# Moving the first weight pair's two high halves to VectorE and ScalarE, with a new order for the opening

## The diff under test

Only the lists of steps change. `whi.0.1` goes from ScalarE to VectorE (first thing after the bias), `whi.0.2` from GpSimd to ScalarE; GpSimd makes no high half of the first three pairs. Around it the order of the opening differs on every queue: on ScalarE the second `const` goes to the front, `norm.1` comes ahead of `xhi.0.0`, the second pair's halves are made second half first, `whi.2.2` comes ahead of the parts of keys and queries, `khi` ahead of `qhi`; GpSimd makes the low halves of pairs 1 and 2 second half first and has `fill.7`, `wlo.3.1` and `whi.5.0` sooner; on TensorE `heads.1.0` comes ahead of `heads.0.2`, `heads.1.1` and `heads.1.2` ahead of `heads.0.4`, and a few steps of the first scores change places; pair 5 is loaded ahead of pair 6. No step is added or left out, and from about `wlo.6.1` on the lists are the same but for where their lines break.

```diff
@@ SP_ORDER
-... w.3.0 w.4.0 w.6.0 w.5.0 w.8.0 w.7.0 w.10.0 ...
+... w.3.0 w.4.0 w.5.0 w.6.0 w.7.0 w.8.0 w.10.0 ...
@@ ACT_ORDER
-brow.0 const.0 bias.0 centre.0.0 norm.0 centre.1.0 table.0 xhi.0.0 norm.1 whi.0.1 xhi.1.0 const.1 whi.1.1 whi.1.2
-whi.2.1 qhi.0.0 khi.0 whi.2.2 whi.3.0 qkeep.0.0 kkeep.0 qhi.0.1 evac.0 khi.1 whi.4.0 qhi.1.0 qkeep.0.1 exp.0 exp.1
-qkeep.0.2 qhi.0.2 qhi.1.1 phi.0 ...
+brow.0 const.0 bias.0 const.1 centre.0.0 table.0 norm.0 centre.1.0 norm.1 xhi.0.0 whi.0.2 xhi.1.0 whi.1.2 whi.1.1
+whi.2.1 whi.2.2 khi.0 qhi.0.0 whi.3.0 qkeep.0.0 kkeep.0 qhi.0.1 qhi.1.0 whi.4.0 khi.1 evac.0 qkeep.0.1 exp.0 qhi.0.2
+exp.1 qkeep.0.2 phi.0 qhi.1.1 ...
@@ DVE_ORDER
-fill.8 eps.0 stats.0 stats.1 bias.0 xlo.0.0 wlo.0.1 xlo.1.0 rope.0.0 qlo.0.0 klo.0 rope.1.0 rope.0.1 qlo.0.1 max.0
-max.1 rope.0.2 rope.1.1 max.2 qlo.0.2 max.3 plo.0 qlo.1.0 qlo.1.1 klo.1 plo.1 ...
+fill.8 eps.0 stats.0 stats.1 bias.0 whi.0.1 xlo.0.0 wlo.0.1 xlo.1.0 rope.0.0 qlo.0.0 klo.0 rope.0.1 rope.1.0 qlo.0.1
+max.0 max.1 qlo.1.0 rope.0.2 rope.1.1 max.2 qlo.0.2 max.3 plo.0 klo.1 qlo.1.1 plo.1 ...
@@ POOL_ORDER
-... rsf.0.0 fill.6 rsf.1.0 whi.0.2 wlo.0.2 wlo.1.1 wlo.1.2 wlo.2.1
-wlo.2.2 wlo.3.2 vparts.0 wlo.4.1 wlo.4.2 whi.6.0 wlo.6.1 wlo.3.1 whi.5.0 wlo.6.2 wlo.5.1 fill.7 whi.7.0 whi.8.0
+... rsf.0.0 fill.6 rsf.1.0 wlo.0.2 wlo.1.2 wlo.1.1 wlo.2.2 wlo.2.1
+fill.7 wlo.3.2 wlo.3.1 vparts.0 wlo.4.2 whi.5.0 whi.6.0 wlo.6.1 wlo.4.1 wlo.6.2 wlo.5.1 whi.7.0 whi.8.0
@@ PE_ORDER
-warm.15 warm.16 warm.17 warm.18 warm.19 lntr.1.0 heads.0.0 heads.0.1 heads.0.2 heads.1.0 heads.0.3 heads.0.4 heads.1.1
-heads.1.2 heads.0.5 qtr.0.0 ktr.0 heads.0.6 heads.0.7 heads.1.3 heads.0.8 scores.0 scores.1 heads.1.4 qtr.0.1 shift.0
-heads.1.5 shift.1 qtr.0.2 scores.2 probt.0 scores.3 shift.2 probt.1 qtr.0.3 ...
+warm.15 warm.16 warm.17 lntr.1.0 warm.18 warm.19 heads.0.0 heads.0.1 heads.1.0 heads.0.2 heads.0.3 heads.1.1 heads.1.2
+heads.0.4 heads.0.5 qtr.0.0 ktr.0 heads.0.6 heads.0.7 heads.1.3 heads.0.8 scores.0 scores.1 qtr.0.1 heads.1.4 shift.0
+heads.1.5 shift.1 qtr.0.2 probt.0 scores.2 scores.3 probt.1 shift.2 qtr.0.3 ...
```

More of the change, by code:

```diff
@@ L77 @@
 SP_ORDER = """
-x.0 x.1 w.0.0 w.1.0 w.2.0 w.3.0 w.4.0 w.6.0 w.5.0 w.8.0 w.7.0 w.10.0 w.11.0 w.9.0 w.12.0 w.15.0 w.14.0 lp.0 w.13.0
+x.0 x.1 w.0.0 w.1.0 w.2.0 w.3.0 w.4.0 w.5.0 w.6.0 w.7.0 w.8.0 w.10.0 w.11.0 w.9.0 w.12.0 w.15.0 w.14.0 lp.0 w.13.0
 w.16.0 w.17.0 w.18.0 late.0 w.19.0 w.20.0 w.22.0 w.21.0 w.24.0 w.26.0 w.25.0 w.23.0 w.27.0 w.28.0 w.30.0 w.31.0 w.29.0
@@ L83 @@
 ACT_ORDER = """
-brow.0 const.0 bias.0 centre.0.0 norm.0 centre.1.0 table.0 xhi.0.0 norm.1 whi.0.1 xhi.1.0 const.1 whi.1.1 whi.1.2
-whi.2.1 qhi.0.0 khi.0 whi.2.2 whi.3.0 qkeep.0.0 kkeep.0 qhi.0.1 evac.0 khi.1 whi.4.0 qhi.1.0 qkeep.0.1 exp.0 exp.1
-qkeep.0.2 qhi.0.2 qhi.1.1 phi.0 exp.2 phi.1 qkeep.0.3 exp.3 phi.2 kkeep.1 exp.4 phi.3 exp.5 qkeep.1.0 phi.4 phi.5
-exp.6 exp.7 qkeep.1.1 phi.6 exp.8 phi.7 whi.10.0 exp.9 phi.8 exp.10 phi.9 evac.1 chi.0 qkeep.1.2 phi.10 exp.11
-whi.11.0 orders.0 qhi.1.2 exp.12 qkeep.1.3 off.0.0 phi.11 exp.13 phi.12 exp.14 xhi.0.1 phi.13 exp.15 square.0.1 phi.14
@@ L89 @@
[L89 to L93, removed]
@@ L94 @@
-silu.0.3 silu.1.3 hhi.0.6 mean.0 hhi.1.6 mean.1 lastoff.0 out.0.1 lastoff.1 out.1.1
+brow.0 const.0 bias.0 const.1 centre.0.0 table.0 norm.0 centre.1.0 norm.1 xhi.0.0 whi.0.2 xhi.1.0 whi.1.2 whi.1.1
+whi.2.1 whi.2.2 khi.0 qhi.0.0 whi.3.0 qkeep.0.0 kkeep.0 qhi.0.1 qhi.1.0 whi.4.0 khi.1 evac.0 qkeep.0.1 exp.0 qhi.0.2
+exp.1 qkeep.0.2 phi.0 qhi.1.1 exp.2 phi.1 qkeep.0.3 exp.3 phi.2 kkeep.1 exp.4 phi.3 exp.5 qkeep.1.0 phi.4 phi.5 exp.6
+exp.7 qkeep.1.1 phi.6 exp.8 phi.7 whi.10.0 exp.9 phi.8 exp.10 phi.9 evac.1 chi.0 qkeep.1.2 phi.10 exp.11 whi.11.0
@@ new lines @@
+orders.0 qhi.1.2 exp.12 qkeep.1.3 off.0.0 phi.11 exp.13 phi.12 exp.14 xhi.0.1 phi.13 exp.15 square.0.1 phi.14 exp.16
+phi.15 exp.17 rexp.0 whi.12.0 whi.15.0 phi.16 hhi.0.0 exp.18 phi.17 whi.13.0 whi.14.0 exp.19 exp.20 phi.18 off.0.1
+phi.19 exp.21 phi.20 exp.22 xhi.0.2 phi.21 whi.16.0 exp.23 phi.22 phi.23 whi.17.0 chi.1 whi.18.0 silu.0.0 hhi.0.1
+whi.20.0 off.1.0 whi.19.0 square.1.1 xhi.1.1 rexp.1 hhi.0.2 whi.21.0 whi.22.0 hhi.1.0 hhi.0.3 off.1.1 whi.24.0 xhi.1.2
+whi.23.0 silu.1.0 silu.0.1 hhi.1.1 whi.25.0 hhi.1.2 whi.27.0 whi.26.0 whi.28.0 hhi.1.3 hhi.0.4 silu.1.1 whi.30.0
@@ L95 @@
+silu.0.2 whi.31.0 whi.29.0 hhi.0.5 whi.32.0 hhi.1.4 silu.1.2 whi.34.0 hhi.1.5 xhi.0.3 xhi.1.3 whi.33.0 silu.0.3
+silu.1.3 hhi.0.6 mean.0 hhi.1.6 mean.1 lastoff.0 out.0.1 lastoff.1 out.1.1
 """
 DVE_ORDER = """
-fill.8 eps.0 stats.0 stats.1 bias.0 xlo.0.0 wlo.0.1 xlo.1.0 rope.0.0 qlo.0.0 klo.0 rope.1.0 rope.0.1 qlo.0.1 max.0
-max.1 rope.0.2 rope.1.1 max.2 qlo.0.2 max.3 plo.0 qlo.1.0 qlo.1.1 klo.1 plo.1 max.4 plo.2 max.5 ctx.0.0 plo.3 max.6
-max.7 plo.4 plo.5 ctx.0.1 max.8 ctx.0.2 max.9 plo.6 plo.7 max.10 ctx.0.3 plo.8 max.11 max.12 plo.9 clo.0 rope.1.2
@@ L101 @@
[L101 to L105, removed]
@@ L106 @@
-hlo.1.4 bstat.0.2 off.0.2 hmul.1.2 back.0.2 hlo.1.5 xlo.0.3 bstat.1.2 off.1.2 back.1.2 fstat.1.3 fstat.0.3 xlo.1.3
-ubias.0 gbias.0 hmul.0.3 gbias.1 hlo.0.6 ubias.1 hmul.1.3 hlo.1.6 bstat.0.3 off.0.3 back.0.3 bstat.1.3 off.1.3
+fill.8 eps.0 stats.0 stats.1 bias.0 whi.0.1 xlo.0.0 wlo.0.1 xlo.1.0 rope.0.0 qlo.0.0 klo.0 rope.0.1 rope.1.0 qlo.0.1
+max.0 max.1 qlo.1.0 rope.0.2 rope.1.1 max.2 qlo.0.2 max.3 plo.0 klo.1 qlo.1.1 plo.1 max.4 plo.2 max.5 ctx.0.0 plo.3
+max.6 max.7 plo.4 plo.5 ctx.0.1 max.8 ctx.0.2 max.9 plo.6 plo.7 max.10 ctx.0.3 plo.8 max.11 max.12 plo.9 clo.0
@@ new lines @@
+rope.1.2 plo.10 qlo.1.2 bstat.0.0 max.13 max.14 back.0.0 plo.11 plo.12 max.15 xlo.0.1 plo.13 max.16 fvar.0.1 max.17
+plo.14 route.0.0 max.18 route.0.1 plo.15 ctx.1.0 plo.16 max.19 hlo.0.0 max.20 plo.17 bstat.0.1 max.21 plo.18 max.22
+back.0.1 plo.19 plo.20 max.23 ctx.1.1 plo.21 xlo.0.2 ctx.1.2 plo.22 plo.23 ctx.1.3 fstat.0.2 clo.1 powers.0.0
+powers.0.1 bstat.1.0 hlo.0.1 back.1.0 xlo.1.1 fvar.1.1 route.1.0 route.1.1 hlo.0.2 hmul.0.0 hlo.1.0 hlo.0.3 bstat.1.1
+back.1.1 fstat.1.2 xlo.1.2 powers.1.0 powers.1.1 hlo.1.1 hmul.1.0 hmul.0.1 hlo.1.2 hlo.0.4 hlo.1.3 hmul.0.2 hmul.1.1
@@ L108 @@
+hlo.0.5 hlo.1.4 bstat.0.2 off.0.2 hmul.1.2 back.0.2 hlo.1.5 xlo.0.3 bstat.1.2 off.1.2 back.1.2 fstat.1.3 fstat.0.3
+xlo.1.3 ubias.0 gbias.0 hmul.0.3 gbias.1 hlo.0.6 ubias.1 hmul.1.3 hlo.1.6 bstat.0.3 off.0.3 back.0.3 bstat.1.3 off.1.3
 back.1.3
@@ L111 @@
 POOL_ORDER = """
-fill.3 fill.5 fill.0 ident.0 fill.4 fill.2 tri.0 fill.1 rsf.0.0 fill.6 rsf.1.0 whi.0.2 wlo.0.2 wlo.1.1 wlo.1.2 wlo.2.1
-wlo.2.2 wlo.3.2 vparts.0 wlo.4.1 wlo.4.2 whi.6.0 wlo.6.1 wlo.3.1 whi.5.0 wlo.6.2 wlo.5.1 fill.7 whi.7.0 whi.8.0
[L114 to L119, removed]
+fill.3 fill.5 fill.0 ident.0 fill.4 fill.2 tri.0 fill.1 rsf.0.0 fill.6 rsf.1.0 wlo.0.2 wlo.1.2 wlo.1.1 wlo.2.2 wlo.2.1
+fill.7 wlo.3.2 wlo.3.1 vparts.0 wlo.4.2 whi.5.0 whi.6.0 wlo.6.1 wlo.4.1 wlo.6.2 wlo.5.1 whi.7.0 whi.8.0 wlo.7.2
+wlo.7.1 wlo.8.2 orders.0 wlo.5.2 wlo.10.1 wlo.8.1 vparts.1 wlo.11.1 rsb.0.0 wlo.11.2 whi.9.0 wlo.9.1 wlo.10.2 rsf.0.1
+wlo.9.2 wlo.12.1 wlo.12.2 wlo.15.1 wlo.14.2 wlo.13.1 rsb.0.1 wlo.14.1 wlo.15.2 wlo.16.1 wlo.16.2 wlo.17.1 wlo.17.2
+rsf.0.2 wlo.18.2 wlo.18.1 rsb.1.0 wlo.20.1 wlo.19.1 wlo.20.2 rsf.1.1 wlo.19.2 wlo.21.2 wlo.22.2 wlo.22.1 wlo.21.1
+rsb.1.1 wlo.24.1 wlo.24.2 rsf.1.2 wlo.23.1 wlo.23.2 wlo.25.2 wlo.27.2 wlo.26.2 wlo.27.1 wlo.26.1 wlo.25.1 wlo.28.1
+wlo.28.2 wlo.30.1 wlo.31.1 wlo.30.2 wlo.29.2 wlo.29.1 wlo.32.2 wlo.32.1 rsb.0.2 wlo.34.1 wlo.31.2 wlo.34.2 rsb.1.2
+rsf.0.3 wlo.33.1 rsf.1.3 wlo.33.2 rsb.0.3 rsb.1.3
 """
@@ L123 @@
 warm.0 warm.1 warm.2 warm.3 warm.4 warm.5 warm.6 warm.7 warm.8 warm.9 warm.10 warm.11 warm.12 warm.13 lntr.0.0 warm.14
-warm.15 warm.16 warm.17 warm.18 warm.19 lntr.1.0 heads.0.0 heads.0.1 heads.0.2 heads.1.0 heads.0.3 heads.0.4 heads.1.1
-heads.1.2 heads.0.5 qtr.0.0 ktr.0 heads.0.6 heads.0.7 heads.1.3 heads.0.8 scores.0 scores.1 heads.1.4 qtr.0.1 shift.0
-heads.1.5 shift.1 qtr.0.2 scores.2 probt.0 scores.3 shift.2 probt.1 qtr.0.3 shift.3 scores.4 probt.2 pv.0 ktr.1 pv.1
+warm.15 warm.16 warm.17 lntr.1.0 warm.18 warm.19 heads.0.0 heads.0.1 heads.1.0 heads.0.2 heads.0.3 heads.1.1 heads.1.2
+heads.0.4 heads.0.5 qtr.0.0 ktr.0 heads.0.6 heads.0.7 heads.1.3 heads.0.8 scores.0 scores.1 qtr.0.1 heads.1.4 shift.0
+heads.1.5 shift.1 qtr.0.2 probt.0 scores.2 scores.3 probt.1 shift.2 qtr.0.3 shift.3 scores.4 probt.2 pv.0 ktr.1 pv.1
 scores.5 shift.4 probt.3 qtr.1.0 shift.5 scores.6 probt.4 scores.7 probt.5 pv.2 pv.3 shift.6 qtr.1.1 shift.7 pv.4
```

## The program it belongs to

```python
x = L0_attn_hidden_states
x = x + _layernorm(_L0_attn_ref(_layernorm(x, axis=-1), L0_attn_w_qkv, L0_attn_b_qkv, L0_attn_w_dense, L0_attn_b_dense), axis=-1)
x = x + _layernorm(_L0_ffn_ref(_layernorm(x, axis=-1), ...), axis=-1)
x = x + _layernorm(_L1_attn_ref(_layernorm(x, axis=-1), ...), axis=-1)
x = x + _layernorm(_L1_ffn_ref(_layernorm(x, axis=-1), L1_ffn_w12, L1_ffn_b12, L1_ffn_w3, L1_ffn_b3), axis=-1)
...
        # _L0_attn_ref, where the change acts
        qkv = jnp.einsum('bsh,oh->bso', hidden_states, w_qkv) + b_qkv
        qkv = qkv.reshape(B, S, N_KV, Q_PER_KV + 2, HEAD_DIM)
        q = qkv[:, :, :, :Q_PER_KV].reshape(B, S, N_HEADS, HEAD_DIM)
        k = qkv[:, :, :, Q_PER_KV]
        v = qkv[:, :, :, Q_PER_KV + 1]
...
        q = _rope(q, cos, sin)
        k = _rope(k, cos, sin)
        k = jnp.repeat(k, Q_PER_KV, axis=2)
        v = jnp.repeat(v, Q_PER_KV, axis=2)
        mask = _blocksparse_mask(S)
        scores = jnp.einsum('bqhd,bkhd->bhqk', q, k) * SM_SCALE
        scores = jnp.where(mask[None, None], scores, jnp.finfo(scores.dtype).min)
        probs = jax.nn.softmax(scores, axis=-1)
        ctx = jnp.einsum('bhqk,bkhd->bqhd', probs, v).reshape(B, S, HIDDEN)
        out = jnp.einsum('bsh,oh->bso', ctx, w_dense) + b_dense
```

## Where the time went without the edit

| | |
|---|---|
| median of 3 runs | 159.49 us (159.26 to 159.78) |
| the profiled execution's own time | 159.79 us |
| its span, slowest core (core 4) | 158.1 us (156.7 to 158.1 over the cores) |
| TensorE products busy | 149.0 us, 94% of the span |
| VectorE, ScalarE, GpSimd busy | 102.1, 99.3, 109.1 us |
| shares of the chain that ended last | PE 83%, DMA 5%, DVE 5%, POOL 2% |

### Its profile

How to read it: one execution, slowest core, us unless ns; L and a number is a source line. 1 busy time by engine, 2 the same in 40 slices (tenths; PEclk the granted TensorE clock), 3 DMA queues, 4 the chain that set the end, 5 groups by cost and what they waited for, 6 DMA issues and landing times.

```text
span 158.1 us, 3079 instructions; the slowest of 8 cores (156.7 to 158.1 us)
## 1 busy us (share of the span) xinstructions
PE 149.0 (94%) x1032; PEld 126.8 (80%) x1032; DVE 102.1 (65%) x240; ACT 99.3 (63%) x179; POOL 109.1 (69%) x116
## 2 busy tenths in 40 slices
PE   6799999999989998999999999999999999999980
PEld 4478989998879787788888878888888877878970
DVE  1644799999999999968737541910205136865594
ACT  3687999899999999839847423906058442035211
POOL 7849999999988689586595870635957979235011
PEclk9999999999999999999999999999999999999997
DMA  5995064624824644691442272070068350000013
GB/s 128 154 317 215 0 263 141 193 79 147 202 82 155 166 137 130 137 359 45 182 132 86 93 207 102 0 265 4 0 234 271 100 192 4 0 0 0 0 34 102
DMA packets 6222, 19.99 MB, mean 126 GB/s; under 512 B 696, under 2 KB 1336, under 8 KB 6208
## 3 DMA queue, kind: packets, MB, share of 16 engines
q1 hardware_dynamic: 5904, 19.52, 40.0%
q10 hardware_dynamic: 304, 0.28, 0.6%
HBM read 19.27 MB, written 0.52 MB: 125 GB/s over the span
## 4 chain that ended last, share of the span: by engine, by line
PE 83%; DMA 5%; DVE 5%; POOL 2%; ACT 1%; issue 1%; SPq 1%; DVEq 0%; ACTq 0%
PE bank L981 29%; PE bank L1118 16%; PE bank L967 12%; PE bank L338 12%; DMA weights_raw<-w 5%; PE bank L1039 3%; PE bank L1079 3%; PE bank L1036 3%; PE bank L344 2%; PE bank L1048 1%; PE bank L1183 1%; POOL weights_hi_lo L452 1%; DVE stats_and_eps L794 1%; DVE x_normed L826 1%; ACT probs L578 1%
## 5 line engine op out<-in xcount | busy, mean ns | idle before, releaser
L452 POOL TENSOR_TENSOR weights_hi_lo<-weights_raw,weights_hi_lo 128x512 fp32r<-128x512 f32 x68 | 86.6, 1297 | 24.0 <-ACT weights_hi_lo L485 23.8
L981 PE MATMUL bank<-weights_hi_lo,xT_hi_lo 128*128 128x512 f32 x192 | 49.7, 400 | 0.0
L981 PEld LDWEIGHTS bank<-weights_hi_lo,xT_hi_lo 128*128 128x128 f32 x192 | 34.7, 188 | 7.6 <-ACT xT_hi_lo L523 0.6
L485 ACT ACTIVATE weights_hi_lo<-weights_raw 128x1024 fp32r<-128x1024 f32 (+1 forms) x32 | 30.7, 984 | 13.0 <-PE bank L1118 6.2
L1118 PE MATMUL bank<-weights_hi_lo,hT_hi_lo 128*128 128x512 f32 (+2 forms) x114 | 30.3, 401 | 0.0
L967 PE MATMUL bank<-weights_hi_lo,xT_hi_lo 128*128 128x256 f32 (+1 forms) x168 | 25.1, 285 | 0.7 <-ACT weights_hi_lo L485 0.4
L967 PEld LDWEIGHTS bank<-weights_hi_lo,xT_hi_lo 128*128 128x128 f32 x168 | 22.5, 189 | 2.1 <-issue 0.6
L1118 PEld LDWEIGHTS bank<-weights_hi_lo,hT_hi_lo 128*128 128x128 f32 (+2 forms) x114 | 20.5, 189 | 4.2 <-ACT hT_hi_lo L612 0.2
L873 DVE TENSOR_TENSOR hT_hi_lo<-bank,hT_hi_lo 128x512 fp32r<-128x512 f32 (+3 forms) x14 | 8.2, 593 | 18.4 <-ACT hT_hi_lo L612 17.9
L762 DVE TENSOR_TENSOR probs_lo<-bank,probs_hi 128x512 f16<-128x512 f32 x24 | 16.2, 684 | 0.2
L757 DVE TENSOR_REDUCE minus_max<-bank 128x2 fp32r<-128x512 f32 (+1 forms) x24 | 16.2, 684 | 0.3
(11 more groups left out here) (145 smaller groups left out, 224.3 us busy)
## 6 DMA issues: line engine op xcount, KB each, us to landing
weights_raw<-w SPq DMA_DIRECT2D x34, 512.0 KB, 4.3
late_rows<-rows SPq DMA_DIRECT2D x1, 512.0 KB, 7.3
x_and_constants<-first SPq DMA_DIRECT2D x1, 308.0 KB, 3.0
x<-x SPq DMA_DIRECT2D x1, 256.0 KB, 3.6
weights_raw<-w SPq DMA_DIRECT2D x1, 256.0 KB, 3.5
out<-x_normed SPq DMA_DIRECT2D x2, 128.0 KB, 1.8
out<-x_normed ACTq DMA_DIRECT2D x2, 128.0 KB, 1.8
local_point<-rows SPq DMA_DIRECT2D x1, 64.0 KB, 4.1
```

The costliest lines, as they stand in the source:

```text
L452: pool.tensor_tensor(lo, full, hi, ALU.subtract).then_inc(w_lo["pool"], 1)
L485: act.activation(hi, full, ACT.Copy).then_inc(w_hi["act"], 1)
L981: ins = pe.matmul(bank, xT[t][:, a, k * P:(k + 1) * P], weight(name, k, b), start=s == 0 and k == 0 and b == 0, stop=final and s == 3 and ...
```

## Expected

TensorE was taken to bound the kernel; up to 0.6 us gained by 13 us, mostly given back at the second pair, summed to -0.1 us, with perhaps another 0.1 from hidden slack: 159.3 us, range 158.6 to 160.1.

## Measured

The kernel needs nearly the same time, 0.4% more.

The changed kernel takes 160.13 us (median of 21 runs) beside 159.49 us before: ratio 1.004, 95% interval 1.0028 to 1.0053. It is slower by 0.6 us. The profiled execution took 160.0 us, its slowest core (core 3) spans 158.3 us.

A forecast was written before the change was run, and what follows sets the result against it.

The forecast's parts named there:

- no change: Whole kernel: time within 0.3% of the kernel before, chance 0.46 (faster by over 0.3% 0.32, slower 0.22).
- TensorE is full from 13 us on: From 13.0 us TensorE hardly stands still (71.55 of 72.00 us busy later); only starts and hold-ups before about 16 us can move.
- The start comes 0 to 0.3 us sooner: First narrow product, at 10.86 us before: starts 0 to 0.3 us sooner, VectorE's copy taking no longer than GpSimd's 0.61 us.
- Both high halves still start at the landing of the pair: First pair, landed at 10.1 us: both high halves still start at the landing, on other engines.
- The wait for GpSimd's low half is hidden and gives 0.3 us: TensorE's wait of about 0.3 us after 12.28 us: four products of tile 1 now stand ahead and hide it.
- Most is given back, as the second pair's halves change places: Second pair, landed at 12.20 us: first half ready at 13.46 instead of 12.83 us, giving back most of up to 0.6 us.
- the order of keys, queries and scores runs TensorE dry between 16 and 26 us: Strongest way to the other side: TensorE runs dry for 0.6 us in all, kernel 160.0 us; slower given chance 0.22.

## Review

### Why the prediction was wrong

The prediction was 159.3 us, range 158.6 to 160.1, with "no change" as the likeliest case. Measured: 160.13 us, ratio 1.004 (1.0028 to 1.0053), slower.

The cause that the runs isolate is a collision of two subtractions. "Fastest" and "slowest core" are means over the runs of a kernel; a core is called undelayed where no load landed late. After the change GpSimd's low half of pair 0 starts at 9.85 us and VectorE's at 9.90, and VectorE's takes 1.80 us in place of 0.69. TensorE waits 0.47 us for it in the middle of the first narrow block, and the span of the fastest core rises from 156.6 to 157.2 us. Three further kernels keep the collision (the changed kernel again, the later order put back, the loads put back) and have their fastest core at 157.2 us. Four kernels with both halves of the change or only one, but no collision on an undelayed core and nothing new in their way, have it at 156.55 to 156.72: the two low halves exchanged between the engines 156.55, VectorE's made one step earlier 156.67, the engine change alone 156.70, the new order alone 156.72. A fifth, with VectorE's half earlier and the old order of the loads, has 156.65. The collision is nearly the whole loss of the fastest core. Of the loss of the time itself it is the largest part that was found, and not all: taking the collision away gave 0.2 us of 0.9 in one series and 0.3 us of 0.7 in another (medians; averaged over the eight cores 0.44 us of 0.61 and 0.45 of 0.78). The rest is taken up at the end of this section.

On an undelayed core the collision needs both parts of the change. Start of the first product of probabilities and values, on such a core:

| | order of before | new order |
|---|---|---|
| engines of before | 24.55 us | 24.65 us |
| engines changed | 24.66 us | 25.10 us |
| engines changed, low halves exchanged | not run | 24.40 us |

Point by point:

- *TensorE is full from 13 us on, so what counts is when it starts and where it is held up before.* Right: 0.35 us late at 15 us became 0.56 at 55 us and 0.6 at the end. It could not be made up.
- *The start comes 0 to 0.3 us sooner, as both halves are copied at the landing.* The size was right, 10.03 to 9.78 us, the way to it was not. VectorE's copy did take only 0.43 us. But on an undelayed core TensorE had been waiting for ScalarE's copy, which stood in the queue until 9.26 us and ended at 9.88; VectorE has the half at 7.89 us, and what TensorE does ahead of the product (transposes and products of zeros) now sets its start.
- *Both high halves still start at the landing of the pair.* This step failed first. It was read from the slowest core, where pair 0 landed at 10.1 us and ScalarE stood free. On the others the pair was first used at 7.7 to 9.1 us, and the queue decides: GpSimd had cast its half at 7.67 us, ScalarE makes the same half at 9.15, behind `norm.1` and `xhi.0.0`. GpSimd's low half moved from 8.37 to 9.85 us.
- *The wait for GpSimd's low half is hidden and gives 0.3 us.* On undelayed cores there was no such wait before: twelve products ran from 10.03 us on and the twenty next from 11.67. What came instead was the 0.47 us wait for VectorE's low half, a term that the prediction had left out. The row in hand pointed at it: on the slowest core before, GpSimd's low half took 1.78 us with VectorE's started 0.06 us ahead of it, while the mean for that operation over the whole profile was 1.30 us. Before, the two met on five of eight cores, and TensorE waited for VectorE's half on three of them, 0.16 to 0.39 us; the change made them meet on every core, 0.05 us apart. So a core that was late before should lose less by the change than one that was not; that is argued, not measured.
- *Most is given back, as the second pair's halves change places.* On the undelayed core it did not happen: ScalarE made the four halves of pairs 1 and 2 from 10.15 us on without a break, and TensorE waited for none. Where pair 1 landed late it did happen. With the new order and the engines of before, one core had the pair at 12.25 us and TensorE waited 1.32 us, until both halves were made at 13.4 us; with VectorE's low half one step earlier one core had it at 12.32 and TensorE waited 1.39 us. Those two cores had the longest spans of their executions (158.3 and 158.4 us).
- *On the other side: the order of keys, queries and scores runs TensorE dry between 16 and 26 us.* The way was wrong, though the time it named, 160.0 us, is close. From the first query transpose to the first product of probabilities and values the changed kernel takes 9.97 us in place of 9.77; with the order of before from that transpose on it still takes 9.95, and with the new order on the engines of before 9.98. The 0.2 us belong to the new order of the opening.

The Trainium skill, "SBUF — State Buffer", section "Who interferes with whom", states that "A DVE instruction with two SBUF inputs contends with a GpSimd instruction that reads SBUF", and that the order of issue decides which of the two is blocked. The traces agree on both orders of start: VectorE 0.05 us behind, 1.80 us in place of 0.69; GpSimd 0.06 us behind, 1.78 in place of 1.30. They also show for how long. On all 44 cores, over the kernels run, on which VectorE's half started at least 0.15 us before the end of GpSimd's, it ended 0.54 to 0.56 us after that end, whether it took 0.72 us, 1.02, 1.54 or 1.80; where GpSimd's started second, it ended 1.15 us after VectorE's end. Both are the operation's own time (0.69 and 1.29 us) less 0.14 us.

How the fastest core's loss reaches the time is only partly settled. The mean slowest core was 158.31 us for the changed kernel, 157.6 to 157.7 for the one before in three of the four series of runs and 158.1 in the fourth, where some cores lost 0.6 to 0.9 us late in the kernel (one of them had a granted clock of 0.90 from 120 to 130 us). Taking the collision away gave the slowest core 0.3 us in one series (158.91 to 158.62) and 0.44 in another (158.48 to 158.04), and the collision-free kernels with the new order still came out at ratios 1.0017 to 1.0040, the lower ends of their intervals at 0.9997 to 1.0015; their slowest core stood 0.1 to 0.5 us above that of the kernel before in the same series. Two waits were seen that could make up the rest; neither was measured by itself. One is that for a late pair 1, told above. The other comes at 34 us: on some cores ScalarE waits up to 1.4 us for the load of pair 10. Putting the loads' order back with the collision kept gave 1.0054, so the new order of the loads is not the main cause; but the wait itself stayed, and its share is not shown. Moving the pair's high half behind three other steps removed it and made a new wait of 0.8 us of TensorE, with a ratio of 1.0041.

### What to carry to other kernels

When work moves to another engine, ask where it stands in that engine's queue, what it makes later on the engine that it left, and which operations of VectorE and GpSimd that both read SBUF now start together; a duration in the trace that is far over its group's mean marks such a pair already. Read the opening on an undelayed core as well as on the slowest: what the slowest waited for (here a load first used 1 to 2.4 us later than elsewhere) is not what the others wait for. And what the fastest core wins (0.55 us here) need not reach the time, which the slowest core sets (0.2 to 0.3 us here).

### What the runs showed of the hardware

- Two subtractions of 128x512 float32, both inputs in SBUF, on VectorE and GpSimd: started 0.05 us apart, the second is held up by 1.11 us (VectorE behind) or 0.49 us (GpSimd behind), and the profile shows it as busy, not as idle. VectorE behind ends 0.54 to 0.56 us after GpSimd's end at any overlap from 0.16 to 1.26 us. With an overlap of 0.12 us at the end (VectorE first) GpSimd took its usual 1.29 us.
- With two such GpSimd subtractions in a row and VectorE's waiting, VectorE's came between them: GpSimd's second, started at 11.10 us, took 1.74 us, VectorE's ended at 11.70 (core 5 of the changed kernel).
- A float32 copy of 128x512 from SBUF to SBUF took 0.43 us on VectorE, 0.61 on GpSimd, 0.62 on ScalarE.
- The first load of 512 KB, issued at 1.7 us on every core, was first used anywhere from 7.1 to 10.1 us, in the same kernel by up to 2.4 us apart from core to core.
